# A two-layer adaLN kernel: order of loads and evacuations in the head, attention begun on half of the tokens

## What was changed

The parameters of the state space are issued ahead of the modulation inputs and the constant forms, and SP holds the modulation matrices until the former and the further weights until the latter have landed. On ACT, M1 is evacuated between the fourth and the fifth HG bank, M2 moves from ACT to POOL, and the copy to wdT moves behind the second normalisation. PE makes all outputs of the first half before those of the second. The first half is then normalised and written to XA, and attention starts on it; the second half's normalisation and turn follow after step 0 of attention, and the kept copy of XP to X1 after step 1 (functions ..._rest). XP and a few areas change place in the arena, so that the second half outlives the start of attention. The core of the diff:

```diff
-        XP, HP = area(0, 2, CH, D), area(TOK, 2, D, CH)
+        XP, HP = area(ARENA - TOK, 2, CH, D), area(TOK, 2, D, CH)
         HG, HS = area(2 * TOK, G, 2 * P), area(3 * TOK, G, B, NCH + 1)
-        YG, H2 = area(TOK, G, 2 * P), \
...
-        N_CONST, N_PARAM, N_ATT, N_FFN = 16 * 7, 16 * 6, 16 * 4, 16 * 12
+        N_CONST, N_PARAM, N_FORMS, N_ATT, N_FFN = 16 * 3, 16 * 4, 16 * 4, 16 * 4, 16 * 12
...
             pe.wait_ge(s.we, 1)
             pe.wait_ge(s.dg, 1)
-            pe.wait_ge(s.modrep_ps, 1)
+            pe.wait_ge(s.forms, N_FORMS)
             for j in range(CH):
                 pe.matmul(PS[:, 4, 0:G * CH], shift[:, CH - 1 - j:CH - 1 - j + P], we[:, :, j:j + CH], start=(j == 0), stop=False)
             pe.matmul(PS[:, 4, 0:G * CH], ident[:, :], dg[:, :, :], start=False, stop=True).then_inc(s.m1_ps, 1)
-            pe.wait_ge(s.wconl, 16)
-            for j in range(4):
-                t = pe.transpose(PS[:, 7, j * P:(j + 1) * P], wcon[:, j, :], ident[:, :])
-            t.then_inc(s.wc_ps, 1)
+            pe.wait_ge(s.psel_m, 1)
             pe.wait_ge(s.pre, 1)
-            pe.wait_ge(s.wc, 1)
             for g in range(G):
-                if g == 12:
-                    pe.wait_ge(s.m1, 1)
-                t = pe.transpose(PS[:, (5, 6, 7, 4)[g // 4], (g % 4) * P:(g % 4 + 1) * P], upre[:, g, :, :], ident[:, :])
+                t = pe.transpose(PS[:, (5, 6, 7, 0)[g // 4], (g % 4) * P:(g % 4 + 1) * P], upre[:, g, :, :], ident[:, :])
                 if g % 4 == 3:
                     t.then_inc(s.upre_ps, 1)
 
@@ -246,9 +239,9 @@
                 if k == 0:
                     pe.wait_ge(s.ln_h, 2)
                     pe.wait_ge(s.uw, 4)
-                    pe.wait_ge(s.psel_m, 1)
                     pe.wait_ge(s.mods_ready, 2)
-                    pe.wait_ge(s.mods_ready, 1)
+                if k == 4:
+                    pe.wait_ge(s.m1, 1)
                 for g in (2 * k, 2 * k + 1):
                     for h in range(2):
                         t = pe.transpose(PS[:, k, ((g % 2) * 2 + h) * P:((g % 2) * 2 + h + 1) * P],
@@ -279,29 +272,48 @@
                     t = pe.transpose(PS[:, k, (g % 4) * P:(g % 4 + 1) * P], YG[:, g, h * P:(h + 1) * P], ident[:, :])
                 t.then_inc(s.yt_ps, 1)
 
-            for k in range(4):
-                mixed(k)
             for q in range(4):
+                mixed(2 * q)
+                mixed(2 * q + 1)
                 turned(2 * q)
+            for q in range(4):
                 turned(2 * q + 1)
-                if q < 2:
-                    mixed(2 * q + 4)
-                    mixed(2 * q + 5)
-
...
+            pe_second_turns(pe, 0)
+            pe.wait_ge(s.wconl, 16)
+            pe.wait_ge(s.y_t, 8)
+            for j in range(4):
+                t = pe.transpose(PS[:, 7, j * P:(j + 1) * P], wcon[:, j, :], ident[:, :])
+            t.then_inc(s.wc_ps, 1)
+
+        def second_bank(k):
+
+            return 2 * k if k < 4 else k
+
+        def pe_second_turns(pe, h):
+
+            for q in range(4):
+                if h == 0:
+                    pe.wait_ge(s.y_t, q + 1)
+                elif q == 3:
+                    pe.wait_ge(s.wc, 1)
+                if q == 3:
+                    pe.wait_ge(s.ln_h, 2 + (CH - SHARE) * (h + 1))
+                else:
+                    pe.wait_ge(s.ln_x, 2 * CH + SHARE * h + 4 * q + 4)
+                if h == 1:
+                    pe.wait_ge(s.t2, 4)
+                for i in range(4):
+                    t = pe.transpose(PS[:, second_bank(4 * h + q), i * P:(i + 1) * P], H2[:, h, 4 * q + i, :], ident[:, :])
+                t.then_inc(s.t2_ps, 1)
+
+        def pe_keep(pe):
+
+            for k in range(8):
+                h, q = k // 4, k % 4
+                pe.wait_ge(*((s.t2, 8) if k < 4 else (s.t1, k - 3)))
+                for i in range(4):
+                    t = pe.transpose(PS[:, 4 + q, i * P:(i + 1) * P], XP[:, h, 4 * q + i, :], ident[:, :])
+                t.then_inc(s.t1_ps, 1)
 
...
         def act_state_space(act):
-            for n, pre in enumerate(("L0", "L1")):
-                act.dma_start(cT[:, n, :], a[pre + "_c"].rearrange("b k -> k b")).then_inc(s.params, 16)
...
-            for t, name in ((srow, "srow"), (chan, "chan"), (powers, "powers"), (signs, "signs"), (anti, "anti"), (shift, "shift")):
+            for t, name in ((srow, "srow"), (chan, "chan")):
                 act.dma_start(t[:, :], a[name]).then_inc(s.consts, 16)
+            for n, pre in enumerate(("L0", "L1")):
+                act.dma_start(cT[:, n, :], a[pre + "_c"].rearrange("b k -> k b")).then_inc(s.wmods, 16)
+            for t, name in ((powers, "powers"), (signs, "signs"), (anti, "anti"), (shift, "shift")):
+                act.dma_start(t[:, :], a[name]).then_inc(s.forms, 16)
             act.preload_act_table_set("natural_log_exp_and_others")
-            act.wait_ge(s.params, N_PARAM)
-            act.activation(sil[:, 0, :], cT[:, :, :].rearrange("p l b -> p (l b)"), ACT.Exp, scale=-1.0).then_inc(s.negexp, 1)
+            act_deviation(act, 0, 0)
             act.wait_ge(s.ct_ps, 1)
             act.activation(C_row[0:S, :], PS[0:S, 0, 0:P], ACT.Copy).then_inc(s.ct_sb, 1)
-            act_deviation(act, 0, 0)
+            act.wait_ge(s.wmods, 16 * 4)
+            act.activation(sil[:, 0, :], cT[:, :, :].rearrange("p l b -> p (l b)"), ACT.Exp, scale=-1.0).then_inc(s.negexp, 1)
             act_normalise(act, 0, 0, XP, HP)
             act.wait_ge(s.powA, 1)
             act.activation(es[:, :, :], ee[:, :, :], ACT.Exp).then_inc(s.expA, 1)
@@ -377,48 +391,43 @@
             act_normalise(act, 0, 1, XP, HP)
             act.wait_ge(s.es, 1)
             act_blocks(act, upre, es[:, :, 1:CH + 1], s.pre)
-            act.wait_ge(s.wc_ps, 1)
-            act.activation(wdT[:, :], PS[:, 7, :], ACT.Copy).then_inc(s.wc, 1)
-            act.wait_ge(s.m1_ps, 1)
-            act_blocks(act, M1[:, :, :].rearrange("p g (c i) -> p g c i", c=CG), PS[:, 4, 0:G * CH].rearrange("p (g i) -> p g i", g=G), s.m1)
-            for k, bank in enumerate((5, 6, 7, 4)):
+            for k, bank in enumerate((5, 6, 7, 0)):
                 act.wait_ge(s.upre_ps, k + 1)
                 act.activation(UW[:, 4 * k:4 * k + 4, :], PS[:, bank, :].rearrange("p (g q) -> p g q", g=4), ACT.Copy).then_inc(s.uw, 1)
-            act.wait_ge(s.e2w, 1)
-            act_blocks(act, M2[:, :, :].rearrange("p g (c i) -> p g c i", c=CG), e2w[:, :, :], s.m2)
             for k in range(8):
+                if k == 4:
+                    act.wait_ge(s.m1_ps, 1)
+                    act_blocks(act, M1[:, :, :].rearrange("p g (c i) -> p g c i", c=CG), PS[:, 4, 0:G * CH].rearrange("p (g i) -> p g i", g=G), s.m1)
                 act.wait_ge(s.hg_ps, k + 1)
                 act.activation(HG[:, 2 * k:2 * k + 2, :], PS[:, k, :].rearrange("p (g q) -> p g q", g=2), ACT.Copy).then_inc(s.hg, 1)
             for k in range(8):
                 act.wait_ge(s.y_ps, k + 1)
                 act.activation(YG[:, 2 * k:2 * k + 2, :], PS[:, k, :].rearrange("p (g q) -> p g q", g=2), ACT.Copy).then_inc(s.yg, 1)
 
...
             act_deviation(act, 1, 0)
             act_normalise(act, 1, 0, XP, H2)
...
+            act_second_inputs(act, (2, 3))
+            act.wait_ge(s.wc_ps, 1)
+            act.activation(wdT[:, :], PS[:, 7, :], ACT.Copy).then_inc(s.wc, 1)
+
+        def act_second_inputs(act, ks):
+
+            for k in ks:
                 act.wait_ge(s.t2_ps, k + 1)
                 for b in range(2):
                     bb, o, turned = second_input(k, b)
                     t = act.activation(o, turned, ACT.Identity, bias=modc[:, 0, 3, bb:bb + 1], scale=modc[:, 0, 4, bb:bb + 1])
                 t.then_inc(s.t2, 1)
 
+        def act_keep(act):
+
+            for k in range(8):
+                h, q = k // 4, k % 4
+                act.wait_ge(s.t1_ps, k + 1)
+                o = X1[:, 2 * h * N:2 * (h + 1) * N].rearrange("p (b k i) -> p b k i", b=2, i=CH)[:, :, :, 4 * q:4 * q + 4]
+                for b in range(2):
+                    t = act.activation(o[:, b, :, :], PS[:, 4 + q, :].rearrange("p (i b k) -> p b k i", i=4, b=2)[:, b, :, :], ACT.Copy)
+                t.then_inc(s.t1, 1)
...
+            dve_outputs(dve, 0, range(4))
+            dve_second_statistics(dve, 0)
+            dve_second_normalise(dve, 0)
+            dve_outputs(dve, 1, (0, 1))
+            dve_second_inputs(dve, (0, 1))
+            dve_outputs(dve, 1, (2, 3))
+            dve_second_statistics(dve, 1)
...
+        def pe_rest(pe, n):
+            if n == 0:
+                pe_second_turns(pe, 1)
+            if n == 1:
+                pe_keep(pe)
+
+        def act_rest(act, n):
+            if n == 0:
+                act_deviation(act, 1, 1)
+                act_normalise(act, 1, 1, XP, H2)
+                act_second_inputs(act, (6, 7))
+            if n == 1:
+                act_keep(act)
+
+        def dve_rest(dve, n):
```

(90 more changed lines are left out.)

## The program it belongs to

```python
h = _layernorm(x, axis=-1) * (1 + ca) + sa
x = x + ga * _L0_attn_ref(h, A_log, B, C, D)   # state-space model as a causal convolution, 16 states
h = _layernorm(x, axis=-1) * (1 + cb) + sb
x = x + gb * _L0_ffn_ref(h, ...)               # 2 layers of local attention and a gated feed-forward
# then layer L1: linear attention and a butterfly feed-forward, each modulated in the same way
mod = (_silu(L0_c) @ L0_wmod).reshape(4, 6, 1, -1)  # sa, ca, ga, sb, cb, gb
```

## Where the time went without the edit

| what | value |
|---|---|
| median of 3 runs | 1110.36 us (1107.91 to 1110.46) |
| the profiled execution's own time | 1109.63 us |
| its span in the profile | 1107.8 us |
| PE, DVE, ACT, POOL busy, share of the span | 84%, 68%, 53%, 56% |
| PE busy, 0 to 20 us | 0.09 us |
| PE busy, 80 to 120 us | 6.49, 7.29, 3.75 and 4.84 us of each 10 |
| granted clock of PE, in the same four stretches | 0.75, 0.50, 0.50 and 0.67 |
| granted clock of PE, 20 to 80 us and 140 to 160 us | 1.00 |

### Its profile

How to read it: one execution, slowest core, us unless ns; L and a number is a source line. 1 busy time by engine, 2 the same in 40 slices (tenths; PEclk the granted TensorE clock), 3 DMA queues, 4 the chain that set the end, 5 groups by cost and what they waited for, 6 DMA issues and landing times.

```text
span 1107.8 us, 22718 instructions
## 1 busy us (share of the span) xinstructions
PE 928.5 (84%) x7813; PEld 632.2 (57%) x7813; DVE 750.0 (68%) x1593; ACT 584.7 (53%) x1337; POOL 616.2 (56%) x363
## 2 busy tenths in 40 slices
PE   2885799999999879979999999997888565763887
PEld 2673377777777654435777777775543254552443
DVE  3685677777777645556777777775466399996442
ACT  2826477777777642236777777775322222121443
POOL 1110676667766645867666666664657078875210
PEclk9995799999999999989999999999899878886999
DMA  8001111111111102212112111211111000000011
GB/s 241 1 1 28 59 42 39 37 44 39 36 36 44 24 19 99 80 31 69 37 38 47 37 36 36 48 34 30 39 57 67 10 9 20 9 1 0 10 29 38
DMA packets 40469, 44.41 MB, mean 40 GB/s; under 512 B 12179, under 2 KB 27486, under 8 KB 40030
## 3 DMA queue, kind: packets, MB, share of 16 engines
q1 hardware_dynamic: 38140, 43.46, 14.4%
q10 hardware_dynamic: 2274, 0.26, 0.2%
HBM read 18.27 MB, written 2.10 MB: 18 GB/s over the span
## 4 chain that ended last, share of the span: by engine, by line
PE 64%; DVE 17%; issue 7%; POOL 5%; ACT 4%; DMA 1%; DVEq 1%; ACTq 1%; POOLq 0%; SPq 0%
PE PS L711 6%; PE PS L716 6%; PE PS L741 6%; PE PS L762 6%; PE PS L776 5%; PE PS L712 5%; PE PS L749 5%; PE PS L725 5%; PE PS L770 3%; PE PS L973 3%; PE PS L1362 3%; PE PS L1370 2%; PE PS L974 2%; POOL arena L1335 2%; DVE PS L1302 2%
## 5 line engine op out<-in xcount | busy, mean ns | idle before, releaser
L896 POOL TENSOR_TENSOR arena<-arena,ropes 128x1024 f32<-128x1024 f32 x64 | 214.2, 3347 | 202.7 <-DVE arena L866 196.1
L903 POOL TENSOR_TENSOR arena<-arena 128x1024 f32<-128x1024 f32 x64 | 151.2, 2362 | 7.3 <-issue 2.4
L823 ACT ACTIVATE arena<-PS,mxs 128x128 f32<-128x128 f32 x512 | 138.6, 391 | 0.3 <-DVE mxs L886 0.3
L848 DVE TENSOR_REDUCE floor<-arena 128x16 f32<-128x1024 f32 x64 | 78.1, 1220 | 87.7 <-ACT arena L804 87.7
L948 POOL TENSOR_TENSOR rsg<-mvg,mhalf 128x4 f32<-128x4 f32 x32 | 32.4, 1012 | 144.9 <-DVE mvg L944 144.1
L804 ACT ACTIVATE arena<-PS 128x1024 f32<-128x1024 f32 x64 | 65.7, 1026 | 82.9 <-PE PS L712 82.9
L1013 ACT ACTIVATE arena<-PS,b1c 128x512 f32<-128x512 f32 (+1 forms) x48 | 32.9, 686 | 110.7 <-PE PS L974 110.7
L886 DVE TENSOR_REDUCE mxs<-PS 128x8 f32<-128x1024 f32 x64 | 78.3, 1224 | 17.8 <-PE PS L741 14.0
L875 DVE TENSOR_TENSOR arena<-arena,ropes 128x1024 f32<-128x1024 f32 x64 | 82.6, 1290 | 11.4 <-DVE arena L866 10.7
L711 PE MATMUL PS<-wqkv,arena 128*128 128x512 f32 x128 | 74.8, 667 | 17.0 <-DVE arena L866 13.2
L776 PEld LDWEIGHTS PS<-arena,wo 128*128 128x128 f32 x512 | 68.6, 196 | 32.7 <-issue 29.0
(11 more groups left out here) (210 smaller groups left out, 1928.2 us busy)
## 6 DMA issues: line engine op xcount, KB each, us to landing
arena<-arena SPq DMA_DIRECT2D x128, 130.0 KB, 2.3
arena<-in_L_ffn_up_weights SPq DMA_DIRECT2D x9, 512.0 KB, 3.8
arena<-in_L_ffn_down_weights SPq DMA_DIRECT2D x9, 512.0 KB, 3.8
arena<-XA SPq DMA_DIRECT2D x128, 32.0 KB, 1.9
arena<-in_L_attn_x SPq DMA_DIRECT2D x2, 1024.0 KB, 6.6
arena<-XB SPq DMA_DIRECT2D x8, 256.0 KB, 2.2
out_x<-arena SPq DMA_DIRECT2D x8, 256.0 KB, 2.3
wqkv<-in_L_ffn_wqkv SPq DMA_DIRECT2D x2, 768.0 KB, 4.6
```

Of the source, the lines that this page charges most:

```text
L823: x = act.activation(EX[:, par % 2, k, :], PS[:, 4 + k // PAIRS, (k % PAIRS) * P:(k % PAIRS + 1) * P], ACT.Exp, bias=mxs[:, k:k + 1])
L896: pool.tensor_tensor(QS, QN[:, par % 2], tab, ALU.mult).then_inc(s.qk_s, 1)
L903: pool.tensor_tensor(QR.rearrange(halves, x=2), QC.rearrange(halves, x=2), QS.rearrange(halves, x=2)[:, :, ::-1, :], ALU.add).then_inc(s.q ...
```

## Measured

Slower: a run takes 1.3% more time than it did.

The change made the kernel slower: 1124.44 us (median of 4, 1122.92 to 1125.24) against 1109.80 us before, a ratio of 1.0133 with a 95% interval of 1.0116 to 1.0151. The profiled execution took 1124.83 us, its span is 1123.0 us.

A forecast was written before the change was run, and what follows sets the result against it. The prediction took a serial chain, with no engine full, to set the head's time. It summed 1110.4 - 16 + 9.5 = 1104 us, less one or two for half clock, so 1103 us, range 1095 to 1109.

The forecast's parts named there:

- a steady pipeline which should only shift: Everything after the first query and key product of attention: claimed to move in time only, with no change in length.
- Parameters first: Head, constants' landing: only x stays ahead of the parameters; first normalisation starts near 15.5 instead of 22.45, 7 us earlier.
- M1 between the fourth and fifth HG evacuation: Head: normalised input's transposes start about 9 us earlier; PE waiting for M1's evacuations takes 4 off; about 5 remain.
- Attention 16 us earlier: End of the head: first query and key product begins near 87.5 instead of 103.64 us.
- One statistics pass, one normalisation and some outputs off the path: Behind the state space: with one half first, these and the kept copies (5.0 us) leave the path, about 11 us.
- The second half: Early attention steps: its normalisation makes step 1 late by about 7 us, kept copies add about 2.5; 9.5 together.
- Less time at half clock: Around attention's first product (2.05 us for its two passes): may give one or two us back.
- The rival that the prediction named: Attention steps 0 to 2: the second half stalls them by 18 us instead of 9.5, time 1112; no separate chance given.

## Looking back

### Why the prediction was wrong

The main cause of the measured outcome is two places in DVE's program. The change leaves DVE with two instructions fewer ahead of attention, so that all later ones stand two places earlier. At the new place DVE's instructions come 0.11 us late (0.36 the first time) in each of six rounds of the first attention loop, just ahead of the product with the cosines of the rotary embedding, which POOL's product with the sines has as its rival. POOL goes first, DVE's product takes 3.36 us instead of 1.23, and the round ends 1.83 us later. With the two places given back by empty semaphore steps the changed kernel took 1110.31 us, 0.9994 of the kernel before (0.9981 to 1.0007). The kernel before, with two redundant waits of DVE left out, took 1123.03 us instead of 1110.79. With the changed kernel's sine made to wait for the cosine, it took 1109.53 us.

The step that failed is the sentence that what follows the head is a steady pipeline which should only shift. It stood without a row: the forecast followed the chain of waits to the first product of attention and put the loop behind it at no change. The loop became 11.0 us longer. DVE's cosine and POOL's sine are in a race there, in the kernel before as well: at three of the four steps of a round DVE starts 0.23 to 0.25 us after the normalisation and POOL at 0.25, so that at most 0.03 us is to spare. That is less than the 0.11 us that the shift by two instructions brings. The profile before held these times, and a cosine of 3.29 us beside a median of 1.23 at the last tile of each layer, where POOL does go first.

The rest, point by point:

- Parameters first: right. The first normalisation was forecast to start near 15.5 and started at 14.32 instead of 22.45 us.
- M1 between the fourth and fifth HG evacuation: right in sum, with both terms too small. The transposes of the normalised input were to start 9 us earlier and started at 37.39 instead of 48.71, 11.3 earlier; 4 us were to be given back and it was 5.7: PE waited 3.8 us, and the 16 transposes behind M1 took 3.67 us where the 16 ahead of it had taken 1.97 (the granted clock was 0.66 from 40 to 50 us, where it had been 1.00 before). About 5 us were to remain: the products with UW behind the transposes (line 261 before) began 5.6 earlier, and the products with the mixing matrices M1 and M2 at 54.87 instead of 59.49, 4.6 earlier.
- Attention 16 us earlier: 11.5 were had. What was missed is the order of those mixing products and the transposes behind them. Now each pair of products is followed at once by the transpose of its own result, so PE waits four times for an evacuation of 0.61 us (as at 58.36) and pays 0.66 us for each group of four transposes. From the first mixing product to the last group in the chain it is 19.2 us instead of 16.0.
- One statistics pass, one normalisation and some outputs off the path: about 11 us were forecast, 4.0 and 6.0 were had (from that last group of transposes to the statistics 1.5 instead of 5.5 us, from there to the first product 16.6 instead of 22.6). The kept copies were put in with all their 5.0 us, but only two pieces of 1.09 us had stood in the chain of waits.
- The second half was to cost 9.5 us: it cost 10.6, close in sum and by luck, for the parts are wrong. Step 1 was to be late by about 7 us and the kept copies to cost 2.5 more; instead the lead of 11.5 us at tile 0 was a lag of 1.1 at tile 1, and by tile 3 it was a lead of 0.95 again. Part of the delay of step 1 is in the rows that follow, and the forecast had no term for it: two DVE instructions on 16 elements per partition took 2.2 us each while POOL ran a product. From the chain of waits after the change:

```profile
102.24 2.24 DVE rsx L434
104.50 0.18 DVE rsx L436
104.71 2.21 DVE rsx L438
```

- Less time at half clock: not had. The granted clock was 0.50 from 80 to 110 us, where it had been 0.75, 0.50 and 0.50, and the first product took 2.05 us as before.

So without the two places the forecast of 1103 us would still have been too low: with them given back, the change gave 0.5 us by the medians (1110.31 against 1110.79), which can't be told from nothing. Head and second half together were forecast to give 6.5 us and gave 0.95 by tile 3; one execution with the old head, that of the kernel before with two waits left out, was 1.6 us ahead there too. The rival that the prediction named, a stall of 18 us in steps 0 to 2, was not it.

What stays open: in the medians the two places are worth 14.1 us in the changed kernel (1124.44 to 1110.31) and 12.2 in the one before; 11.0 are shown tile by tile in the first layer's loop and 0.9 in the second's, where a gap of the same size comes ahead of another DVE product (197.1 us instead of 196.2, and 197.0 in the kernel before with two waits left out). That is all of the 12.2; the other 2 us of the 14.1 were not located, and single executions of one kernel lie up to 6 us apart. Nor is it shown what the gap in DVE's instructions is. The Trainium skill, "Runtime: NRT & Kernel Launch", section "Instruction fetch mechanics", says that an engine's instructions are refilled in blocks of 16 KiB, 256 instructions, and that crossing into the next block is mostly hidden. A gap that keeps its place while the code slides fits such a boundary, but no run here shows the refill itself. Measured here, the gap is 0.11 us (0.36 in the first round), and it cost nothing in the first loop at the old place, where it falls ahead of a step that waits for the normalisation anyway.

### What to carry to other kernels

Where two engines start on the same signal and the loser is held up, look at how much the winner wins by; if it is some hundredths of a microsecond, any edit far ahead that adds or removes an instruction can turn it. Fix the order by a semaphore: with the sine behind the cosine, one wait changed, the kernel took 1109.53 us at the place that otherwise costs 1124.44, though the two attention loops were still 2.6 and 4.5 us longer than in the kernel before. And before a change is blamed or praised for its time, compare the untouched loops: here the edit's own effect could not be told from nothing, and some 12 of the 14.6 us that were lost are shown to come from where the code landed.

### What the runs showed of the hardware

A DVE product with both inputs in SBUF and a POOL product that reads SBUF hardly overlapped: whichever began first kept its length (1.23 us on DVE, 2.37 on POOL), and the other took 3.36 and 3.42, which is the sum of both, 3.60, less the lead (0.09 and 0.03) and another 0.15. It holds for tiny instructions too: 16 elements per partition took 2.24 us behind POOL's product, where the same line had taken 0.18 at 23.11 us. The Trainium skill, "SBUF — State Buffer", section "Who interferes with whom", states that rule, that a DVE instruction with two SBUF inputs contends with a GpSimd instruction that reads SBUF, and that the order of issue decides who blocks; the traces agree, with 1.23 and 3.36 us for the same instruction. New to us was how small the lead is that decides it, 0.03 us and at tile 8 0.01, and that two places in the instruction stream are enough to turn it, at 1.1 to 1.3% of the time.
